# One squares product fewer per chunk, and adjacency strips at other places, in the second pass of a four-layer graph kernel

## The chip, the cores and the metric

The kernel runs on one core of a Trainium2 chip. The metric is the device time of one execution in microseconds. Each timed version is run several times; the median is compared.

## The reference

Input are `x` (4096 x 128) and a dense adjacency matrix `adj` (4096 x 4096), all float32. Four layers follow each other, each added to `x`:

```
x = x + gcn(layernorm(x), adj)       # D^-1/2 (adj + I) D^-1/2 (x W^T + b)
x = x + mamba2(layernorm(x))         # the scan below
x = x + gin(layernorm(x), x2, adj)   # (2 + eps) adj @ x, three-layer MLPs
x = x + experts(layernorm(x))        # 8 gated experts
```

The part that matters here is the end of the mamba2 layer, for rows of 256 inner values:

```
Y = (Y_diag + Y_off + xh * D)
Y = Y * silu(z)
Y = Y * rsqrt(mean(Y * Y, axis=-1) + EPS) * norm_w
out = (Y @ W_out) @ W_lin + b_lin
```

## The kernel before

The adjacency matrix is read in three passes. A pass is 8 blocks of 512 columns (`NB`), a block is 16 strips (`G`) of 128 x 1024 values, 512 KB each. A strip is used by six TensorE products in float16: the matrix is split into a high and a low half, so that three products of halves stand for one in float32. Strips of kind "V" arrive in float32 from `adj_dram`; ScalarE makes the high half (`make_hi`), VectorE the low one (`make_lo`). Strips of kind "H" are read back as halves that were saved earlier. In the second pass the kinds are `VVVVHHVVHHHHVVHH`; in the third all are "H". The loads go through SyncE's queue in order, each behind the release of the ring slot that it writes.

In the second pass (`iter1`), while the strips of block `b` are multiplied, TensorE also does the mamba2 layer for the 512 rows of block `a = b - 1`. `fill(lo, hi)` puts strips between the pieces of that layer. The layer goes: `z_t` transposed, layer norm, transposes of `xhat`, input projections, convolution, and then four chunks (`C`) of 128 rows. For a chunk `c`:

- `chunk_scores`: three transposes (to ScalarE's `xt`), the decay exponents (`rb`, read by ScalarE as `decay`), the scores product in `b2` (`gt`, multiplied into `decay` by VectorE, line 1524) and the `ec` product in `b7` (ScalarE's `grown`, multiplied by VectorE, line 1527).
- `chunk_outputs`: products with `xdt`, `xdd`, `state` and `grown`; VectorE makes `y` (line 1535) and the next `state` (line 1542) of them. It waits for the `y` and `state` of the chunk before.
- GpSimd multiplies `y` by `silu(z)` to `y2` (line 1826); ScalarE squares `y2` into `y` (line 1078).
- `chunk_project`: `y2` times the folded output weights; it waits for `x` of two chunks before.
- `chunk_squares`: both 128-column halves of the squared `y` times a column of ones, two products in float32.
- VectorE takes the sum as `msq` (line 1548), GpSimd makes `rms` (line 1833), VectorE adds the scaled projection to `x` (line 1555).

Every engine runs its instructions in the order written. On VectorE a loop over `step` writes for each step: `decay` and `grown` of chunk `step`, `y` and `state` of chunk `step - 1`, `msq` of `step - 3`, `x` of `step - 4`, and low halves of four strips of the next block at steps 0, 4, 5 and 6 (`SPLIT_LO`). On GpSimd step 3 has an addition of the bias to `x`, 128 x 512 (line 1818).

The last call, `iter1(NB)`, is the seam: there is no strip of the second pass left, and strips of the third pass's first block take their place, in an order given by `LATE` (position to strip; `G` means none).

```
LATE = {12: G, 13: 12, 14: 13}
```

Of the kernel before, what the change touches and what calls it, by code (L numbers as in the profile page):

```python
# [5 lines left out]
ALU = mybir.AluOpType  # L6
# [7 lines left out]
D = 128  # L14
P = 128
# [3 lines left out]
C = BT // P  # L19
GJ = 2  # L20
G = NT // GJ
SLOTS = 8
NBUF = 4
DI, DS, NH, HD = 256, 64, 4, 64
# [11 lines left out]
EXPERT_FILL = (0, 1, 1, 0, 1, 0, 1, 1, 0, 1, 0, 0)  # L36
LATE = {12: G, 13: 12, 14: 13}
LEAD = 4
# [36 lines left out]
def wait(eng, sem, value):  # L75

    if isinstance(value, int) and value <= 0:
        return
    eng.wait_ge(sem, value)


def build(nc, x_in, x2_in, adj_in, par_in, out):
    with ExitStack() as ctx:
# [98 lines left out]
        def as_halves(t):  # L182
# [61 lines left out]
        p0 = {n: sem("p0_" + n) for n in names0}  # L244
        names1 = ("z_sb zt_ps x1 xt_ps xt_sb dtraw_ps proj_ps zp_ps xbc dt_in dt_soft dt da cums_ps zs conv carry act cols "
                  "end_ps rowT_ps dec dece xT_ps xT rb_ps ee ec_ps ec cx c_twice gt_ps m rest mid rows xdt xdd y_ps y y2 ssq ss_ps rv rms o_ps "
                  "x2 x1b st_ps st fhi flo xh_hi xh_lo").split()
# [149 lines left out]
        def _(pe):  # L397
# [152 lines left out]

            def chunk_scores(a, c):
                n = C * a + c
# [22 lines left out]

                wait(pe, p1["m"], n)
                wait(pe, p1["dec"], a + 1)
                wait(pe, p1["dece"], 3 * a + 3)
                if c == 0:
                    mm(b2[:, 0:P], bs[:, cc], cs[:, cc]).then_inc(p1["gt_ps"], 1)  # L580
                else:
                    wait(pe, p1["c_twice"], a + 1)
                    mm(b2[:, 0:P], bs_full[:, cc], cs_twice[:, cc]).then_inc(p1["gt_ps"], 1)

                wait(pe, p1["ec"], n)
                wait(pe, p1["zs"], 2 * a + 2)
                for k in range(2):
                    for e in range(2):
                        h = c * NH + 2 * k + e
                        ins = mm(b7[DS * e:DS * (e + 1), k * P:(k + 1) * P], pick[:, h:h + 1].broadcast_to([P, HD]), rows[:],  # L590
                                 tile_position=(0, DS * e))
                ins.then_inc(p1["ec_ps"], 1)

# [40 lines left out]

            def chunk_squares(b, a, c):
                n = C * a + c
                i = c % 2
                wait(pe, p1["ssq"], n + 1)
                bk = (tr_ps, b2)[c % 2]
                for k in range(2):  # L640
                    ins = mm(bk[:, D:D + 1], y[i][:, k * P:(k + 1) * P], pc("ones", 0, 1),
                             start=(k == 0), stop=(k == 1))
                ins.then_inc(p1["ss_ps"], 1)

            def iter1(b, here, before):
# [54 lines left out]
                if before:  # L700
                    wait(pe, p1["da"], b)
                    wait(pe, p1["xbc"], 3 * a + 2)
                    mm(b2[:, CH:2 * CH], tri[:], da[:]).then_inc(p1["cums_ps"], 1)
# [7 lines left out]
                if before:  # L711
                    chunk_scores(a, 0)
                fill(12, 13)
                if before:
                    chunk_scores(a, 1)
                    chunk_outputs(a, 0)
                    chunk_scores(a, 2)
                    chunk_outputs(a, 1)
                    chunk_project(b, a, 0)
                    chunk_squares(b, a, 0)  # L720
                    chunk_scores(a, 3)
                    chunk_outputs(a, 2)
# [12 lines left out]
                if seam:  # L735
# [433 lines left out]
        def _(dve):  # L1169
# [262 lines left out]
            def iter1(b, here, upcoming):  # L1432
# [57 lines left out]
                wait(dve, p1["xdt"], C * a)  # L1490
                V.scalar_tensor_tensor(out=dt, in0=dts[:, 0], scalar=0.0, in1=dts[:, 3], op0=ALU.max, op1=ALU.add).then_inc(p1["dt"], 1)
                wait(dve, p1["dt"], b)
                V.tensor_tensor(da[:], dt, head[:, 1], ALU.mult).then_inc(p1["da"], 1)
# [25 lines left out]
                for step in range(C + 4):  # L1519
# [9 lines left out]
                    if 1 <= step <= C:  # L1529
# [184 lines left out]
        def _(pool):  # L1714
# [79 lines left out]
            def iter1(b, here, upcoming):  # L1794
# [6 lines left out]
                for step in range(C + 3):  # L1801
                    if step < C:
                        c, n, i = step, C * a + step, step % 2
                        wait(pool, p1["xT"], n + 1)
                        wait(pool, p1["dt"], a + 1)
                        wait(pool, p1["y_ps"], n - 1)
# [129 lines left out]
```

## Time and profile before

| | us |
|---|---|
| median of 3 runs | 1009.94 (1008.3 to 1010.64) |
| profiled execution | 1007.13 |
| its span, first to last instruction | 1005.5 |
| TensorE busy | 944.0 (94%) |
| VectorE busy | 717.7 (71%) |
| ScalarE busy | 605.5 (60%) |
| GpSimd busy | 256.1 (25%) |

Times in rows are microseconds from the span's start. PE is TensorE, PEld its weight loads, DVE is VectorE, ACT ScalarE, POOL GpSimd, SP SyncE. In a row of the order of time the first number is the start, the second the length of the merged instructions, `xN` their number; brackets hold the idle time before them on their engine, and what ended it. A product in float32 appears as two instructions.

### The profile page before, as it was taken

What the parts mean: (1) busy time and instruction counts of PE and PEld (TensorE: products, weight loads), DVE (VectorE), ACT (ScalarE), POOL (GpSimd) and SP (SyncE); (2) the same over time, 40 slices, a digit from 0 to 9 for tenths busy, and PEclk for the clock granted to TensorE, in tenths of its full rate; (3) what the DMA queues carried; (4) which work ended last, traced back from release to release, by engine and by line L of the source; (5) the groups of instructions that cost most, each with busy time, mean ns of one, the idle gap of its engine ahead of it and who ended that gap; (6) DMA issues with size and microseconds to landing.
All of it is one profiled execution on the core that took longest, in us unless ns stands there. A gap on an engine that the chain in (4) does not pass through costs nothing.

```text
span 1005.5 us, 20350 instructions
## 1 busy us (share of the span) xinstructions
PE 944.0 (94%) x6134; PEld 510.4 (51%) x6134; DVE 717.7 (71%) x1747; ACT 605.5 (60%) x917; POOL 256.1 (25%) x299
## 2 busy tenths in 40 slices
PE   3989999999987899999999999989999999999987
PEld 1334444444443556465665646545555555555455
DVE  4878898888567587978788796766574656647366
ACT  4666777767534756657485662626483754838366
POOL 0324444345120325152442514230101001010100
PEclk9989999999999899999999999999999999999998
DMA  9999999999799686959687695746657475574400
GB/s 368 414 417 418 418 419 414 402 402 415 256 417 395 237 317 214 349 204 376 235 310 302 230 348 192 265 146 211 212 176 258 146 243 180 197 248 144 161 1 22
DMA packets 75562, 278.56 MB, mean 277 GB/s; under 512 B 8448, under 2 KB 8448, under 8 KB 75136
## 3 DMA queue, kind: packets, MB, share of 16 engines
q1 hardware_dynamic: 74304, 270.57, 72.4%
q10 hardware_dynamic: 576, 5.38, 1.3%
q0 software_dynamic: 640, 2.10, 0.5%
q8 instruction: 21, 0.34, 0.1%
q14 instruction: 21, 0.17, 0.0%
HBM read 208.80 MB, written 69.21 MB: 276 GB/s over the span
## 4 chain that ended last, share of the span: by engine, by line
PE 52%; ACT 14%; issue 13%; DMA 8%; DVE 7%; POOL 4%; SPq 1%; POOLq 0%; ACTq 0%; DVEq 0%
PE acc_ps L399 32%; PE b_ps L399 16%; DMA ring<-adj_dram 7%; ACT wide L1130 3%; ACT union L1128 3%; DVE x L1655 2%; ACT union L1139 1%; PE tr_ps L399 1%; DVE halves L336 1%; POOL union L1808 1%; ACT halves L328 1%; POOL y L1826 1%; ACT wide L1141 1%; POOL x L1818 1%; ACT L1040 1%
## 5 line engine op out<-in xcount | busy, mean ns | idle before, releaser
L336 DVE TENSOR_TENSOR halves<-ring,halves 128x1024 f16<-128x1024 f32 x128 | 157.9, 1256 | 41.2 <-ACT halves L328 40.8
L399 PE MATMUL acc_ps<-ring,feat 128*128 128x512 f16 x768 | 181.7, 379 | 3.7 <-DVE feat L1429 2.8
L328 ACT ACTIVATE halves<-ring 128x1024 f16<-128x1024 f32 x128 | 131.6, 1050 | 64.8 <-DMA ring<-adj_dram 38.0
L399 PEld LDWEIGHTS acc_ps<-ring,feat 128*128 128x128 f16 x768 | 73.2, 99 | 87.6 <-issue 13.5
L399 PE MATMUL acc_ps<-halves,feat 128*128 128x512 f16 x384 | 93.1, 394 | 16.6 <-DVE halves L336 16.0
L399 PE MATMUL acc_ps<-halves,sup 128*128 128x512 f16 x384 | 91.0, 383 | 3.4 <-DVE halves L336 3.2
L336 DVE TENSOR_TENSOR union<-ring,union 128x1024 f16<-128x1024 f32 x64 | 79.5, 1257 | 15.7 <-ACT union L328 15.6
L399 PE MATMUL acc_ps<-ring,sup 128*128 128x512 f16 x384 | 89.0, 379 | 0.0
L399 PE MATMUL acc_ps<-union,feat 128*128 128x512 f16 x384 | 88.3, 379 | 0.3 <-DVE union L336 0.3
L262 POOL TENSOR_TENSOR spare<-neg_half 128x1 f32<-128x1 f32 x40 | 55.0, 1376 | 124.0 <-DVE deg L1296 79.9
L399 PE MATMUL b_ps<-xt,par 128*128 128x512 f16 x288 | 75.0, 383 | 4.0 <-ACT wide L1130 2.5
L328 ACT ACTIVATE union<-ring 128x1024 f16<-128x1024 f32 x64 | 65.1, 1050 | 18.9 <-DMA ring<-adj_dram 15.5
L1720 POOL TENSOR_TENSOR rstd<-var,neg_half 128x4 f32<-128x4 f32 x24 | 26.2, 1093 | 194.2 <-DVE var L1185 194.2
L1655 DVE SCALAR_TENSOR_TENSOR x<-b_ps,gate,x 128x128 f32 (+1 forms) x256 | 71.5, 343 | 1.0 <-PE b_ps L399 0.6
L1626 DVE TENSOR_TENSOR union<-wide,union 128x512 f16<-128x512 f32 x64 | 44.3, 692 | 38.9 <-ACT wide L1130 38.4
L399 PEld LDWEIGHTS acc_ps<-halves,feat 128*128 128x128 f16 x384 | 37.4, 101 | 65.5 <-issue 24.6
L1856 POOL DMA_DIRECT2D out_dram<-x x8 | 5.0, 622 | 220.9 <-DVE x L1655 220.9
L399 PEld LDWEIGHTS acc_ps<-halves,sup 128*128 128x128 f16 x384 | 36.4, 98 | 47.0 <-DVE halves L336 4.6
L1128 ACT ACTIVATE union<-b_ps,bn_f,bn_s 128x512 f16<-128x512 f32 x64 | 51.8, 810 | 12.3 <-PE b_ps L399 12.1
L399 PEld LDWEIGHTS acc_ps<-union,feat 128*128 128x128 f16 x384 | 36.8, 98 | 44.0 <-issue 4.1
L399 PEld LDWEIGHTS acc_ps<-ring,sup 128*128 128x128 f16 x384 | 38.0, 101 | 38.9
L1808 POOL TENSOR_TENSOR union<-xt,cols 128x256 f32<-128x256 f32 x32 | 23.3, 729 | 119.1 <-ACT xt L1065 119.1
(234 smaller groups left out, 1752.0 us busy)
## 6 DMA issues: line engine op xcount, KB each, us to landing
ring<-adj_dram SPq DMA_DIRECT2D x192, 512.0 KB, 9.0
ring<-saved_halves SPq DMA_DIRECT2D x192, 512.0 KB, 4.9
saved_halves<-halves SPq DMA_DIRECT2D x96, 512.0 KB, 7.3
saved_halves<-union SPq DMA_DIRECT2D x32, 512.0 KB, 9.3
side<-x_dram SPq DMA_DIRECT2D x4, 512.0 KB, 6.6
out_dram<-x POOLq DMA_DIRECT2D x8, 256.0 KB, 3.8
x<-x_dram ACTq DMA_DIRECT2D x1, 1792.0 KB, 15.4
par<-par_dram ACTq DMA_DIRECT2D x1, 1666.5 KB, 10.2
```

Of the source, the lines that this page charges most:

```text
L262: engine.tensor_tensor(o, neg_half[:, 0:1], neg_half[:, 1:2], ALU.add)
L328: nc.scalar.activation(buffer(ph, q)[:, 0], ring[:, q % SLOTS], ACT.Copy).then_inc(hi_done, 1)
L336: dve.tensor_tensor(buffer(ph, q)[:, 1], ring[:, q % SLOTS], buffer(ph, q)[:, 0], ALU.subtract).then_inc(lo_done, 1)
L399: return nc.tensor.matmul(o, l, r, start=start, stop=stop, **k)
L1040: A(zs[:, k], bk[:], ACT.Silu).then_inc(p1["zs"], 1)
L1128: A(h16[e % 3][:, 0], src, ACT.Relu, scale=bn_s[:, e:e + 1], bias=bn_f[:, e:e + 1]).then_inc(p2["h1_hi"], 1)
L1130: A(h1[e % 2][:], src, ACT.Relu, scale=bn_s[:, e:e + 1], bias=bn_f[:, e:e + 1]).then_inc(p2["h1"], 1)
L1139: A(h2_16[k % 3][:, 0], src, ACT.Relu, scale=bn_s[:, E + k:E + k + 1], bias=bn_f[:, E + k:E + k + 1]).then_inc(p2["h2_hi"], 1)
L1626: V.tensor_tensor(h16[e % 3][:, 1], h1[e % 2][:], h16[e % 3][:, 0], ALU.subtract).then_inc(p2["h1_lo"], 1)
L1655: V.scalar_tensor_tensor(out=x[:, t0 + c, :], in0=(b2, b7)[e % 2][:, c * D:(c + 1) * D], scalar=gate[:, c, e:e + 1], in1=x[:, t0 + c, :], ...
L1720: Q.tensor_tensor(rstd[:], var[:], neg_half[:, 0:C], ALU.pow).then_inc(ln_rstd, 1)
L1808: Q.tensor_tensor(h3(xdt[i][:]), h3(xt[i][:, 0:DI]), cols[:, 1, c, :].unsqueeze(2).broadcast_to([P, NH, HD]), ALU.mult).then_inc(p1["xdt"], 1)
```

## The change

1. The two halves of the squared `y` are added on VectorE (one 128 x 128 sum a chunk, in step `c + 2`, semaphore `sqs`), and `chunk_squares` is one float32 product of 128 columns instead of two. It now also waits for `x` of two chunks before.
2. `chunk_squares(a, 0)` moves from behind the projection of chunk 0 to between the scores and the `ec` product of chunk 3.
3. In chunk 0 the `ec` product comes first, then strip 12, then the scores product. Before, strip 12 followed both.
4. Strip 13 moves from behind `chunk_outputs(a, 3)` to between the projection and the squares of chunk 1, ahead of those outputs. Strip 14 takes strip 13's old place; strip 15 alone stands before the projection of chunk 3.
5. In the seam, strip 11 leaves the group before the scores and stands behind the projection of chunk 1; strips 12 and 13 both come last.
6. The semaphore `dt` is merged into `da`; the waits for it keep their meaning.

```diff
-LATE = {12: G, 13: 12, 14: 13}
+LATE = {11: G, 12: G, 13: 11, 14: 12, 15: 13}
...
+                def scores():
...
+                def growth():
...
                 if c == 0:
-                    mm(b2[:, 0:P], bs[:, cc], cs[:, cc]).then_inc(p1["gt_ps"], 1)
+                    growth()
+                    between()
+                    scores()
                 else:
...
+                    scores()
+                    if c == C - 1:
+                        chunk_squares(a, 0)
+                    growth()
...
-            def chunk_squares(b, a, c):
+            def chunk_squares(a, c):
                 n = C * a + c
                 i = c % 2
-                wait(pe, p1["ssq"], n + 1)
+                wait(pe, p1["sqs"], n + 1)
+                wait(pe, p1["x2"], n - 1)
                 bk = (tr_ps, b2)[c % 2]
-                for k in range(2):
-                    ins = mm(bk[:, D:D + 1], y[i][:, k * P:(k + 1) * P], pc("ones", 0, 1),
-                             start=(k == 0), stop=(k == 1))
-                ins.then_inc(p1["ss_ps"], 1)
+                mm(bk[:, D:D + 1], y[i][:, 0:P], pc("ones", 0, 1)).then_inc(p1["ss_ps"], 1)
...
-                    chunk_scores(a, 0)
-                fill(12, 13)
-                if before:
+                    chunk_scores(a, 0, lambda: fill(12, 13))
                     chunk_scores(a, 1)
                     chunk_outputs(a, 0)
                     chunk_scores(a, 2)
                     chunk_outputs(a, 1)
                     chunk_project(b, a, 0)
-                    chunk_squares(b, a, 0)
                     chunk_scores(a, 3)
                     chunk_outputs(a, 2)
                     chunk_project(b, a, 1)
-                    chunk_squares(b, a, 1)
-                    chunk_outputs(a, 3)
                 fill(13, 14)
                 if before:
+                    chunk_squares(a, 1)
+                    chunk_outputs(a, 3)
+                if not seam:
+                    fill(14, 15)
+                if before:
                     chunk_project(b, a, 2)
-                    chunk_squares(b, a, 2)
+                    chunk_squares(a, 2)
                 if not seam:
-                    fill(14, G)
+                    fill(15, G)
                 if before:
                     chunk_project(b, a, 3)
-                    chunk_squares(b, a, 3)
+                    chunk_squares(a, 3)
                 if seam:
                     fill(14, G)
...
+                    if 2 <= step < C + 2:
+                        c, n, i = step - 2, C * a + step - 2, step % 2
+                        wait(dve, p1["ssq"], n + 1)
+                        V.tensor_tensor(y[i][:, 0:P], y[i][:, 0:P], y[i][:, P:2 * P], ALU.add).then_inc(p1["sqs"], 1)
```

## Rows read from the trace of the kernel before

**Rows 1.** The page, busy time and share of the span.
```profile
PE 944.0 (94%) x6134; PEld 510.4 (51%) x6134; DVE 717.7 (71%) x1747; ACT 605.5 (60%) x917; POOL 256.1 (25%) x299
```

**Rows 2.** Busy time of each engine in one steady block, then clock and DMA.
```profile
449.30:490.90 41.60, 40.49 (x293) 24.42 (x290) 34.14 (x94) 27.61 (x47) 15.10 (x19) 1.00 0.78 288
```

**Rows 3.** Order of time on TensorE in that block and the start of the next.
```profile
454.14 0.92 PE L671 MATMUL tr_ps<-par,xhat 128*128 128x128 f32 x4
...
469.77 0.39 PE L399 MATMUL b_ps<-rows,pick 128*128 128x128 bf16 x4
470.89 0.46 PE L399 MATMUL b_ps<-wide 64*128 64x128 f32 x2 [0.74 <-ACT dece L1059]
...
477.19 0.60 PE L399 MATMUL b_ps<-decay,union 128*64 128x128 f32 x8
...
482.85 0.50 PE L399 MATMUL b_ps<-par,y 128*128 128x1 f32 x4
483.50 0.66 PE L399 MATMUL b_ps<-decay,union 128*64 128x128 f32 x8 [0.15 <-issue]
...
486.48 0.68 PE L399 MATMUL tr_ps<-w_ol,y 128*128 128x128 f32 x4
486.99 0.50 PE L399 MATMUL tr_ps<-par,y 128*128 128x1 f32 x4
487.36 2.75 PE L399 MATMUL acc_ps<-ring,sup 128*128 128x512 f16 x12
489.95 0.61 PE L399 MATMUL b_ps<-w_ol,y 128*128 128x128 f32 x4
...
490.96 0.65 PE L664 MATMUL b_ps<-par,z_t 128*128 128x128 f32 x4
...
497.92 0.92 PE L671 MATMUL tr_ps<-par,xhat 128*128 128x128 f32 x4
```

**Rows 4.** Order of time on VectorE and GpSimd in the same block.
```profile
476.37 0.47 DVE L1542 SCALAR_TENSOR_TENSOR state<-state,dend,b_ps 128x64 f32<-128x64 f32 x2
...
478.08 0.61 POOL L1813 TENSOR_TENSOR union<-union,dece 128x256 f32<-128x256 f32 x1
478.12 0.86 DVE L1527 TENSOR_TENSOR grown<-grown,wide 128x256 f32<-128x256 f32 x1
...
481.89 0.42 DVE L1527 TENSOR_TENSOR grown<-grown,wide 128x256 f32<-128x256 f32 x1
481.93 1.51 POOL L1818 TENSOR_TENSOR x<-x,par 128x512 f32 x1
...
485.01 0.61 DVE L1535 SCALAR_TENSOR_TENSOR y<-wide,par,b_ps 128x128 f32<-128x128 f32 x2 [1.54 <-PE b_ps L399]
...
485.70 0.73 POOL L1826 TENSOR_TENSOR y<-y,wide 128x256 f32<-128x256 f32 x1 [1.06 <-DVE y L1535]
...
485.99 0.34 DVE L1555 SCALAR_TENSOR_TENSOR x<-tr_ps,rms,x 128x128 f32 x1
486.25 1.26 DVE L336 TENSOR_TENSOR halves<-ring,halves 128x1024 f16<-128x1024 f32 x1
...
490.93 0.16 DVE L1548 TENSOR_SCALAR msq<-b_ps 128x1 f32<-128x1 f32 x1 [1.29 <-PE b_ps L399]
...
497.34 1.12 DVE L1190 TENSOR_SCALAR xhat<-x,mv,rstd 128x128 f32 x4 [1.13 <-POOL rstd L1720]
```

**Rows 5.** Order of time in block 3, on ScalarE and on TensorE.
```profile
418.88 1.06 ACT L328 ACTIVATE halves<-ring 128x1024 f16<-128x1024 f32 x1 [0.20 <-DMA ring<-adj_dram]
...
425.17 0.43 PE L560 MATMUL b_ps<-par,wide 128*128 128x128 f32 x2 [1.20 <-ACT wide L1051]
```

**Rows 6.** Order of time at the end of block 7, and in the seam.
```profile
615.99 0.61 DVE L1535 SCALAR_TENSOR_TENSOR y<-wide,par,b_ps 128x128 f32<-128x128 f32 x2 [1.54 <-PE b_ps L399]
...
622.19 0.66 PE L664 MATMUL b_ps<-par,z_t 128*128 128x128 f32 x4 [0.32 <-ACT z_t L1012]
...
660.72 0.16 DVE L1548 TENSOR_SCALAR msq<-tr_ps 128x1 f32<-128x1 f32 x1 [0.47 <-PE tr_ps L399]
```

More of the change, by code:

```diff
@@ L244, in build @@
         p0 = {n: sem("p0_" + n) for n in names0}
-        names1 = ("z_sb zt_ps x1 xt_ps xt_sb dtraw_ps proj_ps zp_ps xbc dt_in dt_soft dt da cums_ps zs conv carry act cols "
-                  "end_ps rowT_ps dec dece xT_ps xT rb_ps ee ec_ps ec cx c_twice gt_ps m rest mid rows xdt xdd y_ps y y2 ssq ss_ps rv rms o_ps "
+        names1 = ("z_sb zt_ps x1 xt_ps xt_sb dtraw_ps proj_ps zp_ps xbc dt_in dt_soft da cums_ps zs conv carry act cols "
+                  "end_ps rowT_ps dec dece xT_ps xT rb_ps ee ec_ps ec cx c_twice gt_ps m rest mid rows xdt xdd y_ps y y2 ssq sqs ss_ps rv rms o_ps "
                   "x2 x1b st_ps st fhi flo xh_hi xh_lo").split()
@@ L549, in _, with chunk_scores @@
             mm(b6[:, 0:2 * CH], pc("ones", rows=NH), head_in[:].rearrange("p k c h -> p (k c h)")).then_inc(prep_pe, 1)
-            def chunk_scores(a, c):
+            def chunk_scores(a, c, between=None):
                 n = C * a + c
@@ L574, in chunk_scores @@
                 ins.then_inc(p1["rb_ps"], 1)
-                wait(pe, p1["m"], n)
-                wait(pe, p1["dec"], a + 1)
-                wait(pe, p1["dece"], 3 * a + 3)
+                def scores():
+                    wait(pe, p1["m"], n)
+                    wait(pe, p1["dec"], a + 1)
+                    wait(pe, p1["dece"], 3 * a + 3)
+                    if c == 0:
+                        mm(b2[:, 0:P], bs[:, cc], cs[:, cc]).then_inc(p1["gt_ps"], 1)
+                    else:
+                        wait(pe, p1["c_twice"], a + 1)
+                        mm(b2[:, 0:P], bs_full[:, cc], cs_twice[:, cc]).then_inc(p1["gt_ps"], 1)
+                def growth():
+                    wait(pe, p1["ec"], n)
+                    wait(pe, p1["zs"], 2 * a + 2)
+                    for k in range(2):
+                        for e in range(2):
+                            h = c * NH + 2 * k + e
+                            ins = mm(b7[DS * e:DS * (e + 1), k * P:(k + 1) * P], pick[:, h:h + 1].broadcast_to([P, HD]), rows[:],
+                                     tile_position=(0, DS * e))
+                    ins.then_inc(p1["ec_ps"], 1)
                 if c == 0:
-                    mm(b2[:, 0:P], bs[:, cc], cs[:, cc]).then_inc(p1["gt_ps"], 1)
-                else:
[L582 to L586, printed above, removed]
-                for k in range(2):
[L588 to L592, printed above, removed]
+                    growth()
+                    between()
+                    scores()
+                else:
+                    scores()
+                    if c == C - 1:
+                        chunk_squares(a, 0)
+                    growth()
             def chunk_outputs(a, c):
@@ L700, in iter1 @@
                 if before:
-                    wait(pe, p1["da"], b)
+                    wait(pe, p1["da"], 2 * b)
                     wait(pe, p1["xbc"], 3 * a + 2)
@@ L1490, in iter1 @@
                 wait(dve, p1["xdt"], C * a)
-                V.scalar_tensor_tensor(out=dt, in0=dts[:, 0], scalar=0.0, in1=dts[:, 3], op0=ALU.max, op1=ALU.add).then_inc(p1["dt"], 1)
-                wait(dve, p1["dt"], b)
+                V.scalar_tensor_tensor(out=dt, in0=dts[:, 0], scalar=0.0, in1=dts[:, 3], op0=ALU.max, op1=ALU.add).then_inc(p1["da"], 1)
+                wait(dve, p1["da"], 2 * a + 1)
                 V.tensor_tensor(da[:], dt, head[:, 1], ALU.mult).then_inc(p1["da"], 1)
@@ L1804, in iter1 @@
                         wait(pool, p1["xT"], n + 1)
-                        wait(pool, p1["dt"], a + 1)
+                        wait(pool, p1["da"], 2 * a + 1)
                         wait(pool, p1["y_ps"], n - 1)
```

1 line of the change is left out of this document (removed).

## The prediction, made before the changed kernel was run

> **What bounds the kernel now.** I read the page first: TensorE is busy 94% of the span [rows 1], so a change that only lightens TensorE looks attractive. The change touches the second pass alone (the eight blocks between 304 and 668 us), so next I read one steady block by engine: 40.5 of 41.6 us of TensorE, 34.1 of VectorE [rows 2]. TensorE is nearly full there and VectorE has only 7 us to spare, so the question is where in the block each one waits, and that is in the order of time.
>
> In TensorE's order of time [rows 3] the reader is to see: a stop of 0.74 us before the first chunk's scores product, which waits for ScalarE's `dece`; a squares product every chunk (the four instructions of 486.99 hold the engine 0.37 us, until 487.36); a pause before the fourth chunk's outputs (482.85 to 483.50 is 0.65 us where squares take 0.37, so 0.28 are idle); strips at 1.30 us each (2.59 us for two, 487.36 to 489.95).
>
> The other engines around it [rows 4] show what holds TensorE's successors. The `state` of chunk 0 is finished at 476.84, and `chunk_outputs(a, 1)` (477.19) waits for it. From `y` of the fourth chunk (485.01) a VectorE chain runs to `xhat` of the next block (497.34): 12.33 us, with 1.29 us idle in it at 490.93, where `msq` waits for the last squares. TensorE needs `xhat` at 497.92, first tile ready at about 497.7: both arrive together. So a block is a ring: transposes of `xhat` (454.14), outputs of chunk 1 (477.19), `y` of chunk 3 (485.01), transposes again (497.92), 43.78 us. The sum below is the change of each link.
>
> **First link, to the outputs of chunk 1: -0.29 us.** In chunk 0 `growth()` and strip 12 now stand before the scores product, so its 0.74 us wait is covered by the 1.30 us strip; the strip's low half is made well ahead. TensorE would come to the outputs of chunk 1 at 477.19 - 0.74 = 476.45. But `state` is ready at 476.84 (VectorE runs without a gap from the strip of `SPLIT_LO` step 0, which hangs on ScalarE, and neither moves). So the outputs start at about 476.90: 0.29 of 0.74 us arrive. Bounds: 0 and -0.74.
>
> **Second link, to `y` of chunk 3: +0.66 us.** Squares of chunks 0 and 1 have half the instructions: -0.18 each. The idle 0.28 us before the outputs of chunk 3 goes. Strip 13 is now ahead of these outputs instead of behind them: +1.30. Sum: 1.30 - 0.18 - 0.18 - 0.28 = +0.66. The new wait of squares for `sqs` is hidden: squares 0 stand behind the scores of chunk 3, about 0.1 us after the sum should be there, squares 1 behind strip 13. What queues behind such a wait on TensorE is `growth()` and outputs, so if the cover fails the block pays it whole.
>
> **Third link, `y` of chunk 3 to the next transposes: -0.42 us.** Strips 14 and 15 now alternate with projections, and squares 3 come no later than VectorE wants them: the 1.29 us idle at 490.93 goes. Against it VectorE does two more sums in this stretch. The trace has no 128x128 sum in SBUF here; bounds are `msq` on one column (0.15 us) and `grown` on 256 columns (0.42 us). I take 0.26 us, the step from one 128-column instruction (485.99) to the next (486.25): +0.52. The sum of chunk 2 also starts at about 485.95, while GpSimd's `y2` runs (485.70 to 486.43). VectorE's `grown` at 478.12 shows what this does: 0.86 us instead of 0.42, ending 0.29 us after the GpSimd instruction beside it (478.69). A sum half as wide would end about 0.15 us after 486.43, not at 486.2: +0.35. Link: -1.29 + 0.52 + 0.35 = -0.42 (without that collision -0.77).
>
> The Trainium skill, "SBUF — State Buffer", section "SBUF: two separate sides", says that a VectorE instruction with two SBUF inputs and a GpSimd instruction that reads SBUF exclude each other for a whole instruction, first come first served. By that rule, the sum waits as `grown` does, and the trace agrees (0.86 against 0.42 us); without the rule's collision a block would be worth 0.35 us more.
>
> **Ring:** -0.29 + 0.66 - 0.42 = -0.05 us a block, over the first six blocks -0.3 us. What leaves TensorE there comes back as a wait before the transposes of `xhat`.
>
> **Seventh block: -0.74 us.** Its successor's strips need no low halves on VectorE, so TensorE sets the tail: `y` of chunk 3 at 615.99, transposes of `z_t` at 622.19, 6.20 us [rows 6]. New: `chunk_project(2)` waits for `x` of chunk 0, which ends at 0.98 (485.01 to 485.99) + 0.34 + 0.26 + 0.35 = 1.93 us after `y`, and starts 0.15 later as now; with the projection 0.51 (486.48 to 486.99), squares 0.19, a strip 1.30 and 1.01 from the last strip to `z_t`'s transposes (489.95 to 490.96) that is 5.09: -1.11. With the first two links, +0.37.
>
> **DMA in blocks 2 and 3: -1.8 us.** There ScalarE waits for strips: the second of the two `halves` casts starts at 418.88, just after its strip lands, and TensorE then stops 1.20 us for `xs` (425.17) [rows 5]. Later blocks have not that stop. Strip 14 is used at about 485.3 to 486.6 instead of to 488.66, so SP's queue, which issues in order behind the freeing of that slot, sends its next load 2 us earlier, strip 15's about half a microsecond earlier. I count 0.9 us a block; bounds 0 and 1.2.
>
> **Seam (block 8): +1.06 us.** Strip 11 goes between the third outputs and the fourth: +0.66 as above, and the first link gains nothing, since the scores there wait for ScalarE with or without it. The tail is VectorE's, tile by tile: +0.52 +0.35, less the 0.47 us idle at 660.72 [rows 6]: +0.40. Its two last strips fill a wait that exists anyway.
>
> **Sum:** -0.3 - 0.74 - 1.8 + 1.06 = -1.8 us. The profiled execution took 1007.13 us (its span 1005.5, 1.6 around it), which becomes 1005.3; it lies 2.8 us under the median of the runs, 1009.94, so the median becomes 1008.2.
>
> **Rivals.**
> *TensorE sets the pace after all.* The full 0.74 arrives, the sum doesn't collide (third link -0.77), the DMA gives its bound. Per block -0.74 + 0.66 - 0.77 = -0.85, six times -5.1; block 7 -0.74 - 0.45 - 0.35 = -1.5; DMA -2.4; seam +0.7: -8.3, median 1001.6. For it: 94% busy [rows 1]. Against: `state` at 476.84 and 0.86 us at 478.12.
> *The race in the fourth chunk is lost (slower).* `grown` of chunk 3 starts at 481.89, GpSimd's 1.51 us addition of the bias at 481.93 [rows 4]: 0.04 us decide who goes first. `growth()` of chunk 3 now stands behind squares 0 and their wait. If it comes more than 0.04 us later against GpSimd, `grown` ends 0.29 us after the long addition, 1.3 us late; then `y` and the sum of chunk 1, with about 0.45 us of slack behind strip 13, stop squares 1 for 0.85 us. Seven blocks: +6.0 - 1.8 = +4.2, median 1014.1. Against it: ScalarE's `grown` exponential has some 0.3 us to spare there.
> *The DMA gives nothing back.* The load that decides is that of strip 13, freed by strip 5 behind the transposes, which don't move: -1.8 + 1.8 = 0, median 1009.9.
>
> **How the numbers follow.** 0.2% is 2 us, about what a measurement can tell. Forecast 0.42 (-4 to +1 us: 0.17 faster, 0.25 same), TensorE's pace 0.24 (faster), no DMA gain 0.14 (same), lost race 0.20 (0.19 slower, 0.01 same). Faster 0.41, same 0.40, slower 0.19. The range, 1001.5 to 1013.0, takes in half of either outer rival; the forecast's own is 1006 to 1011.
>
> **What would show it.** Right: the 0.74 us stop gone, outputs of chunk 1 still directly behind `state`; the sum of chunk 2 longer than that of chunk 3 (about 0.6 against 0.3 us); no idle at `msq` of chunk 3; a new wait of 0.2 to 0.6 us before the transposes of `xhat`; blocks 4 to 6 as long as now within 0.3 us, blocks 2 and 3 about 1 us shorter. Wrong: a `grown` of over 1 us in chunk 3, idle TensorE before squares 0 or 1, or a lower granted clock in the seam, where TensorE now stands still longer ahead of the scores.

## The result and the profile after

The changed kernel takes 1002.79 us (1000.88 to 1004.02 over five runs) where the kernel before, run beside it, takes 1008.3 us (1007.81 to 1010.64): ratio 0.9943, interval 0.9928 to 0.9958, faster by 5.5 us or 0.57%. The forecast was a gain of 1.8 us, 1008.2 us. Of the 5.4 us between 1008.2 and 1002.79, 1.6 us are the medians of before (1009.94 in three runs then, 1008.3 in five now); the rest is what the sum below missed, and what differs from one execution to the next. The profiled executions are 1007.13 and 1002.79 us, their spans 1005.5 and 1000.9.

The page, busy time of each engine:

```profile
PE 942.7 (94%) x6070; PEld 504.4 (50%) x6070; DVE 729.2 (73%) x1779; ACT 605.8 (61%) x917; POOL 251.2 (25%) x299
```

Against [rows 1], TensorE has 64 instructions fewer and is still busy 94%; VectorE has 32 more (the sums) and 11.5 us more of busy time, 0.36 us each. Busy time doesn't tell where 4.6 us of span went. The steady block does; this is the stretch of block 4 that answers to [rows 2], in the same columns:

```profile
443.41:484.57 41.16, 40.21 (x285) 23.49 (x282) 35.75 (x99) 27.75 (x47) 14.27 (x19) 1.00 0.78 289
```

0.44 us shorter, TensorE's work less by 0.28, VectorE's more by 1.6. The order of time in this block, TensorE, VectorE and GpSimd, answers to [rows 3, 4]:

```profile
465.85 0.48 PE L399 MATMUL b_ps<-wide 64*128 64x128 f32 x2
...
470.45 0.47 DVE L1554 SCALAR_TENSOR_TENSOR state<-state,dend,b_ps 128x64 f32<-128x64 f32 x2
...
471.02 0.66 PE L399 MATMUL b_ps<-decay,union 128*64 128x128 f32 x8 [0.17 <-issue]
...
473.44 0.65 DVE L1559 TENSOR_TENSOR y<-y 128x128 f32<-128x128 f32 x1
...
475.38 0.42 DVE L1539 TENSOR_TENSOR grown<-grown,wide 128x256 f32<-128x256 f32 x1
...
475.42 1.51 POOL L1834 TENSOR_TENSOR x<-x,par 128x512 f32 x1
...
476.51 1.46 PE L399 MATMUL acc_ps<-halves,sup 128*128 128x512 f16 x6
...
476.99 0.77 DVE L1559 TENSOR_TENSOR y<-y 128x128 f32<-128x128 f32 x1
...
477.81 0.38 PE L399 MATMUL b_ps<-par,y 128*128 128x1 f32 x2
...
478.12 0.66 PE L399 MATMUL b_ps<-decay,union 128*64 128x128 f32 x8
...
479.63 0.61 DVE L1547 SCALAR_TENSOR_TENSOR y<-wide,par,b_ps 128x128 f32<-128x128 f32 x2 [1.81 <-PE b_ps L399]
...
480.32 0.72 POOL L1842 TENSOR_TENSOR y<-y,wide 128x256 f32<-128x256 f32 x1 [1.86 <-DVE y L1547]
480.54 0.65 DVE L1559 TENSOR_TENSOR y<-y 128x128 f32<-128x128 f32 x1
...
481.66 0.68 PE L399 MATMUL tr_ps<-w_ol,y 128*128 128x128 f32 x4 [0.68 <-DVE x L1571]
...
483.17 0.28 DVE L1559 TENSOR_TENSOR y<-y 128x128 f32<-128x128 f32 x1
...
484.83 0.15 DVE L1564 TENSOR_SCALAR msq<-b_ps 128x1 f32<-128x1 f32 x1
...
491.19 0.60 DVE L1202 TENSOR_SCALAR xhat<-x,mv,rstd 128x128 f32 x2 [1.13 <-POOL rstd L1736]
491.59 0.33 PE L683 MATMUL tr_ps<-par,xhat 128*128 128x128 f32 x1
```

The reader is to see, in this order: no stop before the scores product of chunk 0 (465.85); the outputs of chunk 1 (471.02) directly behind `state` (470.92); strip 13 (476.51) covering the sum of chunk 1 to within 0.05 us (477.76 against 477.81), so that squares 1 don't wait; the race of `grown` (475.38) against the bias addition (475.42) won by the same 0.04 us as before; the sums at 0.65, 0.77 and 0.65 us beside GpSimd's `y2`, and at 0.28 alone; no idle time at `msq` of chunk 3; a new stop of 0.68 us before the projection of chunk 2.

The table gives the ring of each block, from its transposes of `xhat` to the next ones, in us. The first link runs to the outputs of chunk 1, the second to `y` of chunk 3, the third to the next transposes. The numbers are differences of starts in the order of time of both executions:

| block | before: ring (first / second / third link) | after |
|---|---|---|
| 1 | 54.00 (33.27 / 7.83 / 12.90) | 50.24 (29.67 / 8.62 / 11.95) |
| 2 | 44.86 (24.12 / 7.83 / 12.91) | 43.37 (22.80 / 8.61 / 11.96) |
| 3 | 44.88 (24.14 / 7.83 / 12.91) | 43.22 (22.65 / 8.61 / 11.96) |
| 4 | 43.78 (23.05 / 7.82 / 12.91) | 43.34 (22.77 / 8.61 / 11.96) |
| 5 | 43.51 (22.77 / 7.83 / 12.91) | 43.44 (22.88 / 8.61 / 11.96) |
| 6 | 43.77 (22.88 / 7.83 / 13.06) | 43.62 (23.09 / 8.61 / 11.92) |
| 7 | 43.96 (22.96 / 7.83 / 13.17) | 44.11 (23.33 / 8.56 / 12.22) |
| seam, `xhat` to the next pass's first product | 42.41 | 45.61 |

So the 4.6 us of span are: block 1 -3.8, blocks 2 and 3 -3.15, blocks 4 to 6 -0.65, block 7 +0.15, the seam +3.2, what lies ahead of the second pass +1.0, what lies behind the seam -1.4.

Two of these, block 1 and the seam, hold more than the change. The clock by stretch (columns as in [rows 2]; the number before the last two is the granted clock as a share of 2.4 GHz), first the kernel before in block 1, then the changed one in its seam:

```profile
333.00:339.00 6.00, 5.95 (x23) 3.17 (x24) 2.21 (x3) 4.73 (x9) 1.23 (x2) 0.50 0.76 299
```

```profile
333.00:339.00 6.00, 5.92 (x56) 3.89 (x56) 2.09 (x3) 5.84 (x13) 1.92 (x3) 1.00 0.97 392
...
640.00:643.00 3.00, 3.00 (x23) 2.23 (x23) 1.76 (x4) 2.31 (x6) 1.79 (x3) 0.52 0.07 25
643.00:654.00 11.00, 10.70 (x122) 7.96 (x118) 7.54 (x22) 4.11 (x11) 7.20 (x10) 1.00 0.06 15
654.00:658.00 4.00, 1.62 (x10) 1.59 (x11) 3.59 (x17) 0.42 (x1) 2.34 (x4) 0.81 0.27 95
658.00:662.00 4.00, 4.00 (x13) 1.77 (x13) 3.32 (x15) 0.82 (x3) 2.13 (x4) 0.50 0.00 0
662.00:666.00 4.00, 4.00 (x17) 1.52 (x14) 3.79 (x5) 0.42 (x2) 1.41 (x2) 0.83 0.67 181
```

Before ran six microseconds of block 1 at 1.2 GHz; after ran the same six at 2.4 (56 matmuls where there were 23), but parts of its seam at 1.2 GHz. Ahead of those the seam shows these stops on TensorE:

```profile
636.86 0.44 PE L560 MATMUL b_ps<-par,wide 128*128 128x128 f32 x2 [1.01 <-ACT wide L1063]
...
638.87 0.46 PE L399 MATMUL b_ps<-wide 64*128 64x128 f32 x2 [0.57 <-ACT dece L1071]
...
655.78 0.68 PE L399 MATMUL tr_ps<-w_ol,y 128*128 128x128 f32 x4 [2.08 <-DVE x L1571]
```

### The profile page after: what moved, and what is told of

Same layout as the page of the kernel before. It is cut to its first block, busy times and chain, and to the rows that moved or that the text cites. A ratio compares the mean times of both kernels' runs of the same rounds, so it can differ in the third digit from the quotient of the medians.

```text
span 1000.9 us, 20290 instructions
## 1 busy us (share of the span) xinstructions
PE 942.7 (94%) x6070; PEld 504.4 (50%) x6070; DVE 729.2 (73%) x1779; ACT 605.8 (61%) x917; POOL 251.2 (25%) x299
## 4 chain that ended last, share of the span: by engine, by line
PE 66%; ACT 12%; DMA 8%; DVE 6%; issue 6%; SPq 1%; DVEq 0%; POOL 0%; ACTq 0%
PE acc_ps L399 38%; PE b_ps L399 24%; DMA ring<-adj_dram 7%; ACT wide L1142 4%; ACT union L1140 3%; DVE x L1671 2%; ACT union L1151 1%; PE tr_ps L399 1%; PE b_ps L560 1%; ACT wide L1153 1%; PE tr_ps L430 1%; DVE union L1654 1%; PE tr_ps L683 1%; DMA saved_halves<-halves 1%; ACT L1052 1%
```

## The experiments

**Theory.** The gain comes from where the strips stand, strip 14 above all: used earlier, it frees its ring slot earlier, SP's queue sends the next loads earlier, and blocks 2 and 3 lose their wait for `xs`; the sum and the single product are about even. **Rival 1:** TensorE sets the pace and what counts is its time: fewer instructions and covered stops. **Rival 2:** the gain isn't the change's at all, but half-speed stretches that fall elsewhere. Every kernel below ran in one job with the kernel before; ratios are to it, and times go with their own job.

**control_before.** The kernel before, unchanged.

> The kernel before once more, unchanged, for a second trace of it. Theory A (the rings of blocks 2 and 3 are shorter in the changed kernel because strips come earlier): here the rings of blocks 1 to 7, from transposes of xhat to the next ones, are again 44.9 us in blocks 2 and 3 and 43.5 to 44.0 in blocks 4 to 7. Theory B (the 3.8 us of block 1 are the half-speed stretch of TensorE's clock at 333 to 340 us, which falls or doesn't fall on dense work from run to run and has nothing to do with the change): block 1 may come out at 54 or near 51 us here. If it is a property of the kernel before, it is 54.0 again. Ratio to before 1.000 within 0.002.

1008.08 us (1005.85 to 1015.09, 13 runs) against 1008.54 (1004.41 to 1015.2, 22 runs): ratio 0.9993 [0.9972, 1.0015]. A difference of 0.57% isn't chance. But one and the same kernel spreads over 1%: the profiled execution (1015.09) has block 1 at 54.82 us and a ring of 48.17 in block 5, with half-speed stretches in both. TensorE also stops for a late load (for ScalarE's `wide`, as in [rows 5]) in its blocks 4, 5 and 6: 0.35, 1.92 and 0.22 us, where the first profile of the same kernel has no such stop. So blocks are compared by their links where the clock is 1.00, and kernels by their medians.

**seam_old.** The changed kernel with the strips of the seam as before.

```
-LATE = {11: G, 12: G, 13: 11, 14: 12, 15: 13}
+LATE = {12: G, 13: 12, 14: 13}
...
-                fill(13, 14)
+                if not seam:
+                    fill(13, 14)
                 if before:
                     chunk_squares(a, 1)
                     chunk_outputs(a, 3)
+                if seam:
+                    fill(13, 14)
```

> The changed kernel with the seam's strips in the old order: strip 11 ahead of the scores, 12 behind the fourth outputs, 13 last. Theory A (moving strip 11 cost the seam 3.2 us, about 1.1 of it the longer way to y of chunk 3 and the collision of the sums, the rest two half-speed stretches of the clock that follow TensorE's new stops of 1.0 and 2.1 us): the seam, from transposes of xhat to the first product of the third pass's MLP, goes back from 44.3 us to 41.3 to 42.0, without the stop of 2.08 us, and the whole gets 2 to 3 us faster than the changed kernel, near 1000 us. Theory B (the stretches at half speed come by themselves): the seam gets shorter by 1 us at most and the whole stays within 1 us of the changed kernel.

1002.1 us (999.71 to 1004.67, 11 runs), ratio 0.9936 [0.9914, 0.9957], beside 0.9943 of the changed kernel: the intervals overlap, and the 2 to 3 us expected don't show in the medians. In the profile the seam is 42.96 us, clock 1.00, against 45.61. Its stops on TensorE:

```profile
652.80 0.38 PE L399 MATMUL b_ps<-par,y 128*128 128x1 f32 x2 [0.72 <-DVE y L1562]
...
656.65 0.68 PE L399 MATMUL tr_ps<-w_ol,y 128*128 128x128 f32 x4 [0.68 <-DVE x L1574]
...
662.48 1.47 PE L399 MATMUL acc_ps<-ring,feat 128*128 128x512 f16 x6 [2.32 <-DVE feat L1444]
```

Without the strip as a cover squares 1 wait 0.72 us for their sum, and the last tiles are waited for as before; this seam is still shorter than the 45.61 us of the changed kernel, which holds half speed, and 0.3 us shorter than the new order at clock 1.00 (below).

**sum_late.** The changed kernel with the sum issued behind the `x` update of the same step instead of ahead of `msq`.

```
-                    if 2 <= step < C + 2:
-                        c, n, i = step - 2, C * a + step - 2, step % 2
-                        wait(dve, p1["ssq"], n + 1)
-                        V.tensor_tensor(y[i][:, 0:P], y[i][:, 0:P], y[i][:, P:2 * P], ALU.add).then_inc(p1["sqs"], 1)
...
+                    if 2 <= step < C + 2:
...
+                        wait(dve, p1["ssq"], n + 1)
+                        V.tensor_tensor(y[i][:, 0:P], y[i][:, 0:P], y[i][:, P:2 * P], ALU.add).then_inc(p1["sqs"], 1)
```

> The changed kernel with the sum behind x of two chunks before on VectorE, instead of ahead of msq. Theory A (the sum of chunk 2 takes 0.65 us because GpSimd's y2 excludes it, and its being ahead of x holds the projection of chunk 2 for 0.68 us): the sum of chunk 2 takes 0.3 to 0.4 us, the stop of 0.68 us before the projection shrinks to 0.1 or none, and the link from y of chunk 3 to the next transposes falls from 11.96 to about 11.7; over seven blocks 1.5 to 2.5 us faster than the changed kernel. Theory B (the sum is slow by itself, 0.65 us wherever it stands, as with both inputs in one buffer that is also the output): it stays 0.65 us and the link stays at 11.9 to 12.0; no gain.

1000.4 us (997.98 to 1001.5, 6 runs), ratio 0.9913 [0.9881, 0.9945]; this interval overlaps with that of the changed kernel too, so the gain is read from the links. Rings of blocks 4 to 6: 42.93, 42.90, 42.90, against 43.34, 43.44, 43.62. The third link is 11.63 instead of 11.96. VectorE and GpSimd in block 4:

```profile
481.25 0.72 POOL L1844 TENSOR_TENSOR y<-y,wide 128x256 f32<-128x256 f32 x1 [2.15 <-DVE y L1547]
481.54 0.34 DVE L1567 SCALAR_TENSOR_TENSOR x<-tr_ps,rms,x 128x128 f32 x1
481.80 0.32 DVE L1572 TENSOR_TENSOR y<-y 128x128 f32<-128x128 f32 x1
```

`x` no longer stands behind the collision, and the sum of chunk 2 takes 0.32 instead of 0.65 us; the 0.68 us stop before the projection of chunk 2 is gone. The collision was real and worth 0.33 us a block in that link.

**seam_old_sum_late** and **best_again.** Both edits together (`seam_old` and `sum_late`), and the same source once more in a later job.

> Both of the foregoing. Theory A: the gains add, 998 to 1000 us, faster than both kernels by 3 us or more. Theory B (the clock's stretches decide, not the order): within 1 us of the changed kernel, 1002 to 1003 us.

> The changed kernel with the sum behind x and the old seam, once more beside the foregoing. 998 to 1000 us, ratio to before 0.990 to 0.992; either theory of the foregoing is read off the difference.

999.1 us (997.89 to 1000.33, 6 runs), ratio 0.9904 [0.9873, 0.9936], then 1000.37 us (998.4 to 1001.33, 6 runs), ratio 0.9927 [0.9907, 0.9947]. Rings of blocks 3 to 7 between 42.7 and 43.2, seam 42.39 and 43.94. The second of these seams has half speed too: a strip at 661.11 takes 2.74 us where it takes 1.47 otherwise. So a clock drop isn't the new seam's alone (control_before and squares_only, with the old one, have one there too).

**squares_only.** The kernel before with the sum and the single product, and nothing moved.

```
-                wait(pe, p1["ssq"], n + 1)
+                wait(pe, p1["sqs"], n + 1)
...
-                for k in range(2):
-                    ins = mm(bk[:, D:D + 1], y[i][:, k * P:(k + 1) * P], pc("ones", 0, 1),
-                             start=(k == 0), stop=(k == 1))
-                ins.then_inc(p1["ss_ps"], 1)
+                mm(bk[:, D:D + 1], y[i][:, 0:P], pc("ones", 0, 1)).then_inc(p1["ss_ps"], 1)
...
+                    if 2 <= step < C + 2:
...
+                        V.tensor_tensor(y[i][:, 0:P], y[i][:, 0:P], y[i][:, P:2 * P], ALU.add).then_inc(p1["sqs"], 1)
```

> The kernel before with the sum on VectorE and one product for squares, nothing moved. Theory A (the sum is only cheap where a strip or scores hide TensorE's wait for it): squares 0 and 1 stand right behind the projections and wait about 1.3 us each for their sum; the link from outputs of chunk 1 to y of chunk 3 goes from 7.83 to about 10 us, the rings of blocks 4 to 6 to 45 to 46, and the kernel gets slower than before by 8 to 14 us. Theory B (64 TensorE instructions fewer are worth 0.09 us each on the busiest engine): 3 to 6 us faster than before. Blocks 2 and 3 keep their stop of about 1.2 us for xs or show it as idle elsewhere, since strip 14 isn't used earlier.

1023.69 us (1020.59 to 1029.46, 6 runs) against 1008.53: ratio 1.0163 [1.0132, 1.0193], slower by 15 us (8 to 14 were expected). TensorE in block 3:

```profile
436.72 0.38 PE L399 MATMUL tr_ps<-par,y 128*128 128x1 f32 x2 [1.26 <-DVE y L1544]
...
441.19 0.38 PE L399 MATMUL b_ps<-par,y 128*128 128x1 f32 x2 [0.65 <-DVE y L1544]
...
445.07 0.68 PE L399 MATMUL tr_ps<-w_ol,y 128*128 128x128 f32 x4 [0.68 <-DVE x L1556]
```

1.26 + 0.65 us of waits for two sums stand in the second link, which grows from 7.83 to 9.60; the third is 13.25. TensorE does less and the kernel is slower: rival 1 falls in the form "fewer instructions".

**moves_only.** The changed kernel with the two products of before and no sum.

```
-                wait(pe, p1["sqs"], n + 1)
+                wait(pe, p1["ssq"], n + 1)
                 wait(pe, p1["x2"], n - 1)
-                mm(bk[:, D:D + 1], y[i][:, 0:P], pc("ones", 0, 1)).then_inc(p1["ss_ps"], 1)
+                for k in range(2):
+                    ins = mm(bk[:, D:D + 1], y[i][:, k * P:(k + 1) * P], pc("ones", 0, 1),
+                             start=(k == 0), stop=(k == 1))
+                ins.then_inc(p1["ss_ps"], 1)
```

> The changed kernel with two products for squares and no sum on VectorE: only the order on TensorE is changed. Theory A (what TensorE saves by one product, VectorE gives back in the tail): link from outputs of chunk 1 to y of chunk 3 8.9 to 9.0 instead of 8.61, link from y to the next transposes 11.6 to 11.8 instead of 11.96, ring of blocks 4 to 6 within 0.2 us of the changed kernel's 43.4, and the whole within 2 us of it. Rings of blocks 2 and 3 at 43.3 to 43.6 too, since strip 14's early use is what shortens them. Theory B (the halved squares are the gain): 3 to 6 us slower than the changed kernel, near the kernel before.

1002.25 us (998.87 to 1003.01, 6 runs), ratio 0.993 [0.991, 0.995], beside 0.9943 with sum and single product. Second link 8.89 (0.28 more), third 11.61 (0.35 less): what the single product gives TensorE, the sum takes on VectorE. The moves carry the gain; what the sum and the single product add is inside the noise.

**strip13_back.** The changed kernel with strip 13 behind the outputs of chunk 3, and strips 14 and 15 together ahead of the last projection, outside the seam.

```
-                fill(13, 14)
+                if seam:
+                    fill(13, 14)
                 if before:
                     chunk_squares(a, 1)
                     chunk_outputs(a, 3)
                 if not seam:
-                    fill(14, 15)
+                    fill(13, 14)
...
                 if not seam:
-                    fill(15, G)
+                    fill(14, G)
```

> The changed kernel with strip 13 behind the fourth outputs again (strips 14 and 15 together ahead of the projection of chunk 3), the seam as changed. Theory A (strip 13 fills the wait for the sum of chunk 1 and nothing else can): the link from outputs of chunk 1 to y of chunk 3 stays at 8.6 us with 1.3 us idle ahead of squares 1, the tail becomes TensorE's, 13.2 instead of 11.96 us, each ring 1.2 us longer, the whole 6 to 9 us slower than the changed kernel. Theory B (the +0.66 us that I charged for moving strip 13 is a real cost of its place): link down to 7.4, ring 0.5 us shorter.

1011.74 us (1009.75 to 1014.85, 10 runs), ratio 1.0029 [1.0013, 1.0044]: slower than before. TensorE in block 3:

```profile
438.76 0.38 PE L399 MATMUL b_ps<-par,y 128*128 128x1 f32 x2 [1.13 <-DVE y L1560]
...
442.61 0.68 PE L399 MATMUL tr_ps<-w_ol,y 128*128 128x128 f32 x4 [0.68 <-DVE x L1572]
```

The second link is still 8.61 although the 1.30 us strip has left it, since squares 1 now wait 1.13 us; the strip is then paid again in the third, 13.25 (1.29 more). Rings 44.5 to 44.7 in blocks 2 to 5. The stop for `xs` in block 3 is 0.42 us here, although strip 14 isn't early. That a longer ring gives the loads more time may be the reason, but isn't shown: blocks 6 and 7 of this execution have stops of 1.38 and 0.84 us. So an earlier strip 14 is not the only thing that moves that wait.

**chunk0_old.** The changed kernel with scores, growth and strip 12 of chunk 0 in the old order.

```
                 if c == 0:
-                    growth()
-                    between()
                     scores()
+                    growth()
+                    between()
```

> The changed kernel with chunk 0's order as before (scores product, ec product, strip 12). Theory A (state on VectorE holds the outputs of chunk 1, so only 0.2 to 0.3 of the 0.74 us arrive): the stop for dece of 0.5 to 0.74 us is back, the first link 23.0 to 23.1 instead of 22.8 in blocks 4 and 5, the whole 1 to 2 us slower than the changed kernel. Theory B (the whole stop counts): first link 23.5, 4 to 5 us slower.

1006.66 us (1003.63 to 1010.93, 12 runs), ratio 0.9975 [0.996, 0.9991]. The stop is back in block 4:

```profile
468.43 0.46 PE L399 MATMUL b_ps<-wide 64*128 64x128 f32 x2 [0.74 <-ACT dece L1071]
```

In blocks 3 to 5 the first link is 22.95 to 23.23 us, 0.18 to 0.51 us more than in the changed kernel: that much of the 0.74 us covered arrives (0.29 was predicted). In block 6 it is 0.12 less. By the ratios the piece is worth 0.32%, 3.2 us (1 to 2 were expected; each ratio is known to about 0.15%). The rings of blocks 2 to 7 explain 1.6 us of it. Block 1 is 52.13 against 50.24 there, with half speed at 334 us that the changed kernel's profile has not.

**moves_seam_old.** moves_only and seam_old together: no sum, old seam.

> Only the strips and products of the second pass's chunks moved, two products for squares, no sum on VectorE, the seam's strips in the old order. Theory A (the moves are the gain, the sum and the halved squares cancel): seam 40.5 to 41.5 us from transposes of xhat to the third pass's first MLP product, rings of blocks 4 and 5 at 43.0, the whole 997 to 1000 us, level with the version that has the sum behind x. Theory B (the halved squares are worth 64 products of TensorE): 3 us or more slower than that version.

1000.27 us (998.27 to 1000.65, 6 runs), ratio 0.9927 [0.9908, 0.9946]: the same ratio as best_again, which has the sum in its better place. Rings 43.02 to 43.2 in blocks 2 to 7, seam 42.37 at clock 1.00. The sum adds nothing that these ratios show, even where it doesn't collide with `x`.

**strip14_alone.** The kernel before with one strip moved: 14 ahead of the projection of chunk 2.

```
                 fill(13, 14)
+                if not seam:
+                    fill(14, 15)
                 if before:
                     chunk_project(b, a, 2)
                     chunk_squares(b, a, 2)
                 if not seam:
-                    fill(14, G)
+                    fill(15, G)
```

> The kernel before with strip 14 alone moved, from behind the squares of chunk 2 to ahead of the projection of chunk 2. Theory A (the load freed by strip 14 is what shortened blocks 2 and 3): the stop of 1.2 us for xs in block 3 goes, rings of blocks 2 and 3 at 43.6 to 43.9 instead of 44.3 to 44.9, those of blocks 4 and 5 unchanged at 43.5 to 44.0, the whole 1 to 2 us faster than before. Theory B (the low halves of the next block's strips, written earlier because msq of chunk 3 is not waited for, free the loads): rings of blocks 2 and 3 stay at 44.3 to 44.9, the whole within 1 us of before.

1003.01 us (1001.96 to 1005.71, 10 runs), ratio 0.9955 [0.994, 0.997]. One line gives 0.45 of 0.57%, more than the 1 to 2 us expected. Rings 43.17, 43.17, 43.17 in blocks 2 to 4, with the old second link, 7.83. In block 3, where [rows 5] show 0.20 us of waiting for a strip and 1.20 for `xs`:

```profile
415.84 1.99 ACT L328 ACTIVATE halves<-ring 128x1024 f16<-128x1024 f32 x2
...
423.05 0.43 PE L560 MATMUL b_ps<-par,wide 128*128 128x128 f32 x2
424.98 0.46 PE L399 MATMUL b_ps<-wide 64*128 64x128 f32 x2 [0.74 <-ACT dece L1061]
...
442.58 0.16 DVE L1550 TENSOR_SCALAR msq<-tr_ps 128x1 f32<-128x1 f32 x1 [0.37 <-PE tr_ps L399]
...
444.68 0.16 DVE L1550 TENSOR_SCALAR msq<-b_ps 128x1 f32<-128x1 f32 x1 [0.51 <-PE b_ps L399]
```

Both `halves` casts run back to back, and the stop for `xs` is gone (the 0.74 us one for `dece` is still there). And with one strip instead of two ahead of the projection of chunk 3, `msq` of chunk 3 idles 0.51 us instead of 1.29: the third link is 0.35 us shorter in every block (12.56 instead of 12.91 in blocks 1 to 5). This second effect the theory didn't name, and it leaves room for the rival in the expectation, that earlier low halves free the loads. SyncE's queue decides between them. Here it is behind `y` of chunk 3 of block 2, first before, then with strip 14 moved:

```profile
396.35 0.35 DVE L1535 SCALAR_TENSOR_TENSOR y<-wide,par,b_ps 128x128 f32<-128x128 f32 x1 [1.54 <-PE b_ps L399]
...
398.87 0.33 SPq L355 DMA_DIRECT2D saved_halves<-halves  x1
400.32 1.69 SPq L368 DMA_DIRECT2D ring<-adj_dram  x2
```

```profile
395.94 0.35 DVE L1537 SCALAR_TENSOR_TENSOR y<-wide,par,b_ps 128x128 f32<-128x128 f32 x1 [1.54 <-PE b_ps L399]
...
398.46 0.33 SPq L355 DMA_DIRECT2D saved_halves<-halves  x1
399.04 2.21 SPq L368 DMA_DIRECT2D ring<-adj_dram  x2
```

The store of strip 1's halves, which waits for its low half on VectorE, leaves 2.52 us behind `y` in both: the low half didn't come earlier. The load behind it, of strip 6 into the slot of strip 14, left 1.45 us after that store and now leaves 0.58 us after it. The load of strip 7 leaves 0.35 us earlier behind `y` and lands 9.79 us behind it instead of 12.19, and the loads queued behind it land 2.2 to 2.5 us earlier too. So the queue waited for the use of strip 14, as theory A has it. The wait isn't gone for good, though: with strip 14 early as well, sum_late, seam_old_sum_late, best_again and moves_only stop 0.95, 1.18, 0.58 and 0.90 us for `xs` in block 2 (0.25 at most in block 3), while moves_seam_old, with the same block 2 as moves_only, has no stop. Something that differs between executions of the same code decides there.

Rival 2 falls as the whole cause: strip14_alone, moves_only and the others show shorter links in blocks at clock 1.00. It stays as part of what the two profiles differ by in block 1 and the seam.

## Why the prediction was right in direction and too small

**The frame held.** The ring through `xhat`, outputs of chunk 1 and `y` of chunk 3 is what the measured block follows, and the time of 1002.79 us lies inside the range of 1001.5 to 1013.0, though below the forecast's own 1006 to 1011 and near what the rival "TensorE sets the pace" gave (1001.6). It came there by other terms, in part by luck (block 1, below). Of the rival "TensorE sets the pace" the DMA's bound came (2.25 of 2.4 us), but not the rest (0.74 us arriving, no collision): 0.28 us arrived in block 4, and the collision is there. The third link passed the -0.77 of that rival, by terms that it didn't have. The lost race didn't come: `grown` of chunk 3 takes 0.42 us.

**First link: -0.29 predicted, -0.28 in block 4** (23.05 to 22.77). `state` holds the outputs, as said. But blocks 5 and 6 have +0.11 and +0.21, although the 0.74 us stop is gone there too; in seam_old, with the same code in these blocks, they have -0.08 and -0.22. The size is right in one block, not shown in each.

**Second link: +0.66 predicted, +0.79 measured.** The prediction took 0.64 us off for the squares and the pause, and 0.48 came: squares 0 hold TensorE 0.23 us instead of 0.37 (0.18 less was predicted), and squares 1 with the pause behind them 0.31 (477.81 to 478.12) instead of 0.65 (0.46 less was predicted). The cover of the wait by strip 13 held, with 0.05 us to spare; squares_only and strip13_back show the price of losing it, 1.26 and 1.13 us for one product, as the prediction's "pays it whole" had it.

**Third link: -0.42 predicted, -0.95 measured.** This is the failed size of the steady block. The 1.29 us at `msq` went, as predicted. The sum of chunk 2 costs 0.57 us from its start to `msq` (0.61 predicted): this term was right, and the sum ends 0.15 us after GpSimd's `y2` (481.19 against 481.04), as predicted. That of chunk 3 was put at 0.26, but the stretch it stands in, from one low half to the next, grew by 0.08 us only, from 2.18 to 2.26. These are the ends of the stretch, before and after; its start before, 486.25, is in [rows 4]:

```profile
488.43 1.22 DVE L336 TENSOR_TENSOR halves<-ring,halves 128x1024 f16<-128x1024 f32 x1
```

```profile
481.44 1.21 DVE L336 TENSOR_TENSOR halves<-ring,halves 128x1024 f16<-128x1024 f32 x1
...
483.70 1.21 DVE L336 TENSOR_TENSOR halves<-ring,halves 128x1024 f16<-128x1024 f32 x1
```

By the Trainium skill, "SBUF — State Buffer", section "SBUF: two separate sides", a VectorE instruction with two SBUF inputs and a GpSimd instruction that reads SBUF exclude each other; the trace agrees (0.65 to 0.77 us against 0.28 alone). The whole VectorE chain from `y` to `xhat` is 11.56 us, not 12.33, so -0.77 where I had -0.42: 0.18 of the 0.35 missed is the term of chunk 3's sum, the rest steps of 0.04 to 0.08 us each. And TensorE takes `xhat` up 0.40 us after it starts, not 0.58, so another -0.18: before, TensorE came that much later than `xhat` allowed, and now both come together. I had expected a new wait of 0.2 to 0.6 us ahead of these transposes, and the row of 491.59 has none. The wait stands ahead of the projection of chunk 2, 0.68 us, where my sum for the steady block had none; from there TensorE runs without a stop to the transposes.

**Ring: -0.05 predicted; -0.44, -0.07 and -0.15 in blocks 4, 5 and 6**: off by up to 0.4, and by more than the 0.3 I had allowed in block 4.

**Block 7: -0.74 predicted, +0.15 measured.** The tail was nearly right: the third link fell by 0.95 (1.11 predicted). The first link rose by 0.37, by a stop that the kernel before has not there. ScalarE and TensorE of the changed kernel in block 7:

```profile
588.10 1.06 ACT L328 ACTIVATE halves<-ring 128x1024 f16<-128x1024 f32 x1 [0.22 <-DMA ring<-adj_dram]
```

```profile
594.38 0.43 PE L560 MATMUL b_ps<-par,wide 128*128 128x128 f32 x2 [0.84 <-ACT wide L1063]
```

That is the picture of [rows 5] in another block: a load is late. It isn't the price of the change or of a shorter ring: seam_old runs the same code up to the end of block 7 and has no such stop there (first link 22.58), nor have sum_late, best_again, moves_only and moves_seam_old, whose rings are as short or shorter. strip13_back, with longer rings, has it again. So it differs between executions, and by what is open.

**DMA in blocks 2 and 3: -0.9 each predicted, -1.5 and -1.66 measured.** With block 4's -0.44 taken off, the load's share is 1.05 and 1.2 us, at the bound that I gave (1.2) rather than the 0.9 that I took. strip14_alone has -1.7 in each, 0.35 of it from the third link, so 1.35 is over that bound. The step as written was not right: the next load doesn't leave 2 us earlier. It left 3.97 us behind `y` of chunk 3 and leaves 3.62 us behind it in the changed kernel (3.10 in strip14_alone), since the store of strip 1's halves stands ahead of it in the queue and waits for VectorE's low half, which the sum of chunk 2 makes 0.52 us later. The load after it gains 0.95 us. And the -0.9 is taken against one execution: control_before, the same kernel, stops 0.64 us in block 3 where the first profile has 1.20.

**Block 1: about 0 predicted, -3.8 measured.** Not foreseen, and mostly not the change. Of it -0.95 is the third link and +0.79 the second, as elsewhere; -3.6 us are the first link (33.27 to 29.67), and there before has the half-speed stretch at 333 us, which the changed kernel has not. Four kernels run the instructions of before in this link: before, control_before, strip14_alone and squares_only. They take 33.27, 34.09, 32.09 and 29.78 us. The first three have half speed at 333 to 345 us; squares_only has it at 310 us, and full speed at 333 us:

```profile
310.00:317.00 7.00, 6.26 (x19) 2.62 (x18) 3.51 (x6) 3.57 (x5) 0.63 (x1) 0.54 0.97 346
333.00:339.00 6.00, 5.01 (x44) 3.38 (x46) 2.76 (x4) 5.85 (x13) 1.81 (x3) 1.00 0.93 363
```

So the old order reaches 29.78 us too, 0.1 from the changed kernel's 29.67. The same instructions differ by 4.3 us here from one execution to another, and no run shows that the change has a part in the 3.6 us.

**Seam: +1.06 predicted, +3.2 measured.** The prediction named the danger, a lower granted clock, and didn't price it. Two of the profiles with the new seam order and clock 1.00 throughout (strip13_back and chunk0_old) have 43.3 us: +0.9, the predicted size. The remaining 2.3 us goes with half speed. That is in three of five profiles with the new seam, for 7 to 10 us (changed kernel, sum_late, moves_only: 45.61, 45.06, 44.49 us). With the old one it is in three of eight, for 3 us each and later in the seam (best_again, control_before, squares_only); the other five are at clock 1.00 (42.4 to 43.0 us). Nor does the stop of 2.08 us bring it by itself: strip13_back has the same stop at clock 1.00. That the new order makes the drop longer or more frequent is possible, not shown.

**Sum.** -1.8 became -4.6 in the span. The 2.8 us between them are, each measured less predicted: -3.7 in block 1, -1.25 in blocks 2 and 3, -0.5 in blocks 4 to 6, -0.4 outside the second pass, against +0.9 in block 7 and +2.1 in the seam. Terms that missed in both directions partly cancelled. What these two profiles show of the change at clock 1.00 is -3.7 us in the rings of blocks 2 to 7, -0.2 in the last two links of block 1 and +0.9 in the seam: -2.9 us. The other -1.7 of the 4.6 is the first link of block 1, half speed in the seam and what lies outside. The medians, 5.5 us apart (4.2 to 7.3 by the interval), say more than 2.9; why is open.

## What to carry to other kernels

Ask of each piece of independent work which buffer its end frees and what queue waits behind that buffer: moving one strip two microseconds forward gave most of the gain of the whole change. Take a second profile of the kernel before into account as well: late loads and half speed stood in other blocks there, and what looks like an effect of a change in one block can be such a difference. Taking work from the fullest engine to one that is half free gains nothing if the path runs through the second: the sum cost 15 us where nothing covered its wait, and just paid for itself where a strip did. The best versions, moves_seam_old (no sum, old seam) and seam_old_sum_late, are at 0.9927 and 0.9904 to 0.9927 of the time before, both below the changed kernel's 0.9943, their intervals overlapping with it.

## What the runs showed of the hardware

A 128x128 float32 addition in SBUF takes 0.28 us on VectorE alone and 0.65 to 0.77 beside a GpSimd instruction that reads SBUF. Four instructions of the squares' product hold TensorE 0.37 us until the next one starts (squares 0 and 2 of before), two hold it 0.31, 0.23 and 0.14 us (squares 1, 0 and 2 of after), so halving them saved 0.14 to 0.23 us. The sum beside GpSimd's `y2` ends 0.15 us after it. The granted clock was at 1.2 GHz for some 3 to 7 us at a time, also where TensorE was 99% busy by the records (333 to 339 us in before, behind a stop of 2.40 us), and the place differs between executions of one source (best_again and seam_old_sum_late). One such strip took 2.74 us instead of 1.47. The 22 runs of before in one job lie between 1004.41 and 1015.2 us; that these stretches make the spread was not tested.
